# The spare jobs of the context in the scan of a two-layer decoder: most one or two steps later, the last four products in one step

## The chip, the cores and the metric

The kernel runs on all 8 cores of one Trainium2 chip, one batch element a core. Each core does the whole decoder for its 256 tokens, and the cores exchange nothing. The metric is the device time in microseconds of the slowest core; lower is better. PE is TensorE, DVE is VectorE, ACT is ScalarE, POOL is GpSimd, and SP is the engine that issues the transfers.

## The reference

The input `x` has 8 x 256 tokens of width 256, and `ctx_768` is a context of 8 x 256 tokens of width 192. Six blocks follow each other, each added to `x`; all but the last bias terms need the block before:

```
x = x + mamba(layernorm(x))              # two directions, 512 channels, 16 states
x = x + cross_attention(layernorm(x), ctx_768)
x = x + ternary_ffn(layernorm(x))
x = x + latent_attention(layernorm(x))   # 8 heads
x = x + cross_attention_2(ctx_768, layernorm(x), mask)
x = x + lowrank_ffn(layernorm(x))
```

Only the first block concerns the change. For each direction, each of the 16 states n and each of the 512 channels d, a recurrence runs over the 256 positions:

```
dA  = exp(delta * A)          # per state
dBu = delta * B * x           # per state
h   = dA * h + dBu            # over the 256 positions
y  += h * C                   # summed over the 16 states
```

The second block's keys, values and folded weights depend on the context alone, not on `x`, so they can be made while the first block runs.

## The kernel before

The kernel is written with one instruction stream per engine, in order, and semaphores between them. The mamba block holds its 512 channels as 4 chunks of 128 partitions, so that one state of one direction is one tile of 128 x 1024 numbers. Each of the 32 steps (16 states, two directions; steps 16 to 31 run backwards) handles one such tile, and five pieces of work make a step s:

- the **injection**: du_t times the step's B, scaled by ACT (`inject_turned`, L565) in 14 of the steps and by POOL (L427) in the others, then turned by 8 transposes on PE into one of two PSUM areas (`injected`, L974);
- the **decay**: four exponentials on ACT (L634) into one of four buffers. The buffer of steps 0, 4, 8, ... is printed `b_region`, that of the others `soft_region`;
- the **scan** on DVE (L1496), which needs both. Its result has four buffers too; the buffer of steps 3, 7, 11, ... is printed `soft_region` and the others `state`;
- the **readout**: times C, on POOL (L439) in 24 steps and on DVE (L1521) in steps 2, 6, 10, 14, 19, 23, 27 and 31. For the DVE's readouts PE makes a C row first (L962). There are three readout buffers, so the readout of step s waits until PE has summed step s - 3;
- the **sum** on PE: 8 transposes that accumulate the readout into y (L993), three steps behind.

In its step s PE runs, in this order: the injection of step s + 1 (after scan s - 1, whose PSUM area it reuses), the C row if step s is read out by DVE, the sum of step s - 3, and then the spare job of that step, if there is one. ACT runs in its step s: the injection of step s if it is ACT's, the copy that ends a spare job, if one is due, and the decay of step s (after scan s - 4). So ACT may run up to three steps ahead of DVE. POOL runs in its step s the injection of step s + 2 and the readout of step s - 1.

The **spare jobs** make what the second block needs from the context, in one PSUM bank (`SPARE`). Since they share that bank, each job begins on PE only when ACT has copied the job before it out (`spare_begins`, the semaphore `spare_saved`). `qb` folds the query bias, `c_turn` turns the normalized context, `k0` and `v0` are its keys and values (four products each, L934), `gq` folds the query weight into the keys (L937), `kb` is the key bias row (two products, L939), `vo` multiplies the values with the output weight (four products, L940). The table `SPARE_JOBS` gives the steps in which PE runs each product; `FILLED` is its inverse. The copy on ACT is due in the step `EMPTIED`, which is the last product's step plus `DBUF` = 4, at most 31. `c_turn` needs the normalized context `c_norm`, which ACT writes in its step 9 after DVE's `c_shift`. `du_0` and `du_1` turn the second direction's du and are not touched.

After the last step PE sums step 29, makes the first half of another product of the context (`context_keys(0)`, L1055, after `vo` has been copied), and sums steps 30 and 31. Then DVE multiplies by the gate (L1559), and from there a chain of blocks, each waiting for the one before, runs to the end.

Of the kernel before, what the change touches and what calls it, by code (L numbers as in the profile page):

```python
# [168 lines left out]
def decoder_kernel(nc, dram):  # L169
    with ExitStack() as stack:  # L170
        def sb(name, shape, dt=F32):
            return stack.enter_context(nc.sbuf_tensor(name, shape, dt))
# [64 lines left out]
        k0_t, v0_t, gq_t, vo = context_kv["k0_t"], context_kv["v0_t"], after_diag["gq_t"], after_diag["vo"]  # L237
# [3 lines left out]
        qb = sb("qb", [P, 2])  # L241
# [93 lines left out]
        def half(ap, h):  # L335
# [6 lines left out]

        SPARE_JOBS = (("du_0", (4,)), ("du_1", (6,)), ("qb", (8,)), ("c_turn", (10,)), ("k0", (12, 12, 13, 14)),
                      ("v0", (16, 16, 17, 18)), ("gq", (20, 20, 21, 22)), ("kb", (24, 24)), ("vo", (26, 26, 27, 28)))
        JOBS = [*(name for name, _ in SPARE_JOBS), "ternary"]
        FILLED = {step: (name, steps) for name, steps in SPARE_JOBS for step in steps}
        EMPTIED = {min(steps[-1] + DBUF, STEPS - 1): name for name, steps in SPARE_JOBS}

# [1532 lines left out]
```

How the kernel before makes its waits and increments, by code:

```python
        @block.sync  # L356
        def _(sp):
            sp.dma_start(x_sb[:, :, :], dram["x"].rearrange("p (t d) -> p t d", t=T)).then_inc(s["x_in"], 16)
            sp.dma_start(region["head"][:, :], dram["head"]).then_inc(s["head_in"], 16)
            sp.dma_start(region["inproj"][:, 0:IN_X], dram["inproj"][:, 0:IN_X]).then_inc(s["in_x_in"], 16)
            sp.wait_ge(s["in_x_in"], 16)
            for d in range(2):
                for lo, n in ((d * XP, XP), (2 * XP + d * DIN, DIN)):
                    sp.dma_start(region["proj"][:, lo:lo + n], dram["proj"][:, lo:lo + n]).then_inc(s[f"proj_in_{d}"], 16)
            sp.dma_start(region["inproj"][:, IN_X:2 * IN_X], dram["inproj"][:, IN_X:2 * IN_X]).then_inc(s["in_z_in"], 16)
            for d in range(2):
                sp.wait_ge(s["xdbl_saved"], d + 1)
                sp.dma_start(c_dram[d], xdbl[RANK + NSTATE:RANK + NSTATE + NPOOL, d, :]).then_inc(s["c_stored"], 16)
                sp.wait_ge(s["c_stored"], 16 * (d + 1))
                for g, (lo, hi) in enumerate(C_GROUPS):
                    src = c_dram[d:d + 1, lo:hi, :].partition_broadcast(P).rearrange("p a n l -> p (a n) l")
                    if d:
                        sp.wait_ge(s["read_pool"], hi)
                    sp.dma_start(c_rows[:, lo:hi, :], src).then_inc(c_in[g], 16)
                if d == 0:
                    sp.dma_start(region["context"][:, :], dram["context"]).then_inc(s["context_in"], 16)
```

## Time and profile before

| | us |
|---|---|
| median of 3 runs | 208.07 (207.74 to 208.42) |
| the profiled execution's own time | 206.82 |
| its span, slowest core (core 5) | 204.7 |
| spans of the 8 cores | 204.1 to 204.7 |

The profiled execution is 2.1 us longer than its span, and 1.25 us shorter than the median. Times in rows are in us from the start of the span of core 5. The 32 scans run from 30.1 us to 113.7 us; what stands before is the input projection, what stands after 115.4 us are the other five blocks.

A timeline row gives start, duration, engine, line, operation, the tile written and those read, the shape and how many instructions were merged. The bracket gives the idle time of the engine ahead of it, and what ended it. One fp32 matmul counts as two instructions in such a row, so "x4" of L934 or L940 are two products. The last instruction of a PE group overlaps the next group, so the distance from start to start is what a group costs, and its printed duration says when its result is there.

### The profile page before, as it was taken

The numbers are of one execution on the slowest core, as the hardware profiler recorded it, in microseconds if no ns is written. First come the engines' busy times: TensorE is split into PE (matmuls) and PEld (weight loads), VectorE is DVE, ScalarE is ACT, GpSimd is POOL, SyncE is SP. The second block draws the span as 40 slices with busy tenths as digits, with TensorE's granted clock in tenths as the row PEclk, the third lists the DMA queues.
The fourth block names the chain that finished last, engine by engine and source line by source line (L and its number), as shares of the span: only waits on it lengthen the run. The fifth ranks groups of instructions, "written<-read, shape, count | busy, mean of one in ns | idle before, by whom it ended". The sixth has DMA issues, their size and how long they took to land.

```text
span 204.7 us, 3539 instructions; the slowest of 8 cores (204.1 to 204.7 us)
## 1 busy us (share of the span) xinstructions
PE 185.6 (91%) x1307; PEld 143.1 (70%) x1307; DVE 149.8 (73%) x238; ACT 135.1 (66%) x326; POOL 107.1 (52%) x114
## 2 busy tenths in 40 slices
PE   7677898999897999999999999999879999969994
PEld 5455666897787788898988786676555578446573
DVE  3279459999989799999999547963796455585522
ACT  3383699994799999999979323354487234484171
POOL 1500049999999969999999941400233020062020
PEclk9999999999999999999999999999999999999999
DMA  5380499999350004000000000000000000000001
GB/s 119 73 258 18 58 241 322 355 347 305 138 131 0 2 3 120 35 0 3 0 0 3 0 0 0 5 0 0 0 3 0 2 3 0 0 0 0 3 0 51
DMA packets 2802, 13.30 MB, mean 65 GB/s; under 512 B 330, under 2 KB 994, under 8 KB 2530
## 3 DMA queue, kind: packets, MB, share of 16 engines
q1 hardware_dynamic: 2786, 13.09, 22.0%
q8 instruction: 10, 0.16, 0.3%
q14 instruction: 6, 0.05, 0.1%
HBM read 12.80 MB, written 0.29 MB: 64 GB/s over the span
## 4 chain that ended last, share of the span: by engine, by line
PE 39%; POOL 21%; DVE 13%; ACT 13%; issue 9%; DMA 3%; SPq 0%; DVEq 0%; POOLq 0%; ACTq 0%
POOL ro_region L439 13%; POOL inject L427 6%; DMA inproj_sb<-inproj_dram 3%; ACT soft_region L634 3%; PE ps L1219 3%; PE ps L993 2%; PE ps L974 2%; DVE xc_region L1452 2%; PE ps L864 2%; PE ps L1294 2%; ACT delta_region L690 2%; PE ps L1341 2%; PE ps L1077 2%; DVE x_sb L1589 2%; PE ps L860 2%
## 5 line engine op out<-in xcount | busy, mean ns | idle before, releaser
L439 POOL TENSOR_TENSOR ro_region<-state,b_region 128x1024 f32<-128x1024 f32 x20 | 47.5, 2394 | 0.7 <-DVE state L1496 0.4
L634 ACT ACTIVATE soft_region<-delta_region,a_neg 128x255 f32<-128x255 f32 x96 | 40.7, 520 | 0.0
L1496 DVE TENSOR_TENSOR_SCAN state<-soft_region,ps 128x1024 f32<-128x1024 f32 x16 | 36.0, 2273 | 2.3 <-ACT soft_region L634 1.5
L974 PE MATMUL ps<-head_sb,inject 128*128 128x128 f32 x256 | 33.9, 275 | 1.5 <-DVE state L1496 1.1
L993 PE MATMUL ps<-head_sb,ro_region 128*128 128x128 f32 x256 | 33.5, 274 | 0.2 <-POOL ro_region L439 0.2
L974 PEld LDWEIGHTS ps<-head_sb,inject 128*128 128x128 f32 x256 | 28.7, 141 | 6.2 <-issue 3.8
L993 PEld LDWEIGHTS ps<-head_sb,ro_region 128*128 128x128 f32 x256 | 28.5, 141 | 3.2 <-issue 2.0
L427 POOL TENSOR_SCALAR inject<-inproj_sb,bt 128x512 f32<-128x512 f32 x34 | 23.3, 707 | 0.1
L481 POOL TENSOR_TENSOR x_sb<-x_sb,rows 128x512 f32<-128x512 f32 x4 | 5.2, 1294 | 33.3 <-DVE ro_region L1571 19.2
L1496 DVE TENSOR_TENSOR_SCAN state<-b_region,ps 128x1024 f32<-128x1024 f32 (+1 forms) x9 | 18.3, 2038 | 0.8 <-PE ps L974 0.7
L565 ACT ACTIVATE inject<-inproj_sb,bt 128x512 f32<-128x512 f32 x28 | 18.9, 736 | 0.0
L819 PE MATMUL ps<-ones 128*128 128x256 bf16 x110 | 16.1, 297 | 2.5 <-DVE xc_region L1452 1.5
L1496 DVE TENSOR_TENSOR_SCAN soft_region<-soft_region,ps 128x1024 f32<-128x1024 f32 x8 | 18.1, 2263 | 0.0
L819 PEld LDWEIGHTS ps<-ones 128*128 128x128 bf16 x110 | 11.2, 106 | 6.7 <-DVE xc_region L1452 2.2
L634 ACT ACTIVATE b_region<-delta_region,a_neg 128x255 f32<-128x255 f32 x32 | 13.8, 519 | 0.0
L657 ACT ACTIVATE var_sb<-moments_sb,eps_c 128x1 f32<-128x1 f32 x10 | 3.0, 297 | 16.3 <-DVE moments_sb L1580 16.3
L1452 DVE SCALAR_TENSOR_TENSOR xc_region<-ps,head_sb,xc_region 128x256 f32<-128x256 f32 x24 | 9.6, 478 | 3.9 <-ACT xc_region L533 3.9
L414 POOL TENSOR_SCALAR inject<-inproj_sb,bt 128x256 f32<-128x256 f32 x4 | 1.9, 478 | 19.2 <-DVE inproj_sb L1467 19.2
L439 POOL TENSOR_TENSOR ro_region<-soft_region,b_region 128x1024 f32<-128x1024 f32 x4 | 9.4, 2362 | 2.1 <-PE ps L993 2.1
L517 POOL TENSOR_SCALAR delta_region<-delta_region,rinv_sb 128x512 f32<-128x512 f32 x4 | 2.7, 692 | 13.7 <-DVE rinv_sb L1692 13.7
L1219 PE MATMUL ps<-head_sb,delta_region 128*128 128x128 f32 x48 | 7.3, 284 | 2.7 <-POOL delta_region L517 1.4
L690 ACT ACTIVATE delta_region<-ps,negm 128x256 f32<-128x256 f32 x16 | 7.4, 482 | 3.5 <-DVE negm L1678 3.4
(279 smaller groups left out, 349.5 us busy)
## 6 DMA issues: line engine op xcount, KB each, us to landing
layers_sb<-layers_dram SPq DMA_DIRECT2D x1, 4072.0 KB, 30.4
context_sb<-context_dram SPq DMA_DIRECT2D x1, 2517.0 KB, 19.0
b_region<-c_scratch SPq DMA_DIRECT2D x2, 768.0 KB, 8.0
inproj_sb<-inproj_dram SPq DMA_DIRECT2D x2, 512.0 KB, 6.8
b_region<-c_scratch SPq DMA_DIRECT2D x2, 512.0 KB, 6.3
proj_sb<-proj_dram SPq DMA_DIRECT2D x2, 256.0 KB, 4.3
b_region<-c_scratch SPq DMA_DIRECT2D x2, 256.0 KB, 4.6
rows<-rows_dram SPq DMA_DIRECT2D x1, 512.0 KB, 30.2
```

Of the source, the lines that this page charges most:

```text
L427: last = pool.tensor_scalar(inject[:, step % INJ, :].rearrange("p (t e) -> p t e", t=T)[:, t, :], du_t[d][:, t, :], bt[:, d, t, n:n + 1], ...
L439: pool.tensor_tensor(chunks(readout[:, step % RO, :]), chunks(state[step % HBUF]), c_rows[:, n:n + 1, :].broadcast_to([P, CH, SEQ]), ALU.m ...
L481: pool.tensor_tensor(x_sb[:, :, :], x_sb[:, :, :], row(name).unsqueeze(1).broadcast_to([P, T, DM]), ALU.add).then_inc(s["x_biased"], 1)
L565: return act.activation(dst, src, ACT.Copy, scale=scale)
L634: last = act.activation(chunks(decay[step % DBUF])[:, c, lo:hi], chunks(delta[d])[:, c, lo:hi], ACT.Exp, scale=a_neg[:, d, at:at + 1])
L690: act.activation(pexp_of(quad)[:, r * keys:(r + 1) * keys], sp[:, r * keys:(r + 1) * keys], ACT.Exp, scale=scale, bias=negm_of(quad)[:, r: ...
L819: pe.matmul(bank[:, 0:SEQ], spin[:, 0:P], spin, start=True, stop=True, skip_group_check=True)
L974: last = pe.transpose(INJECT[step % 2][:, c * SEQ + t * P:c * SEQ + (t + 1) * P], inject[:, step % INJ, t * DIN + c * P:t * DIN + (c + 1) ...
L993: last = pe.matmul(half(Y, t)[:, c * P:(c + 1) * P], chunks(readout[:, step % RO, :])[:, c, t * P:(t + 1) * P], ident[:, :], start=False, ...
L1219: last = pe.transpose(turned_in(quad)[:, at:at + P], pexp_of(quad)[:, r * keys + kc * P:r * keys + (kc + 1) * P], ident[:, :])
L1452: dve.scalar_tensor_tensor(out=xc[d][:, c + i, :], in0=xpad[c + i][:, at:at + SEQ], scalar=tap, in1=xc[d][:, c + i, :], op0=ALU.mult, op1= ...
L1496: dve.tensor_tensor_scan(state[step % HBUF][:, lo:hi][:, way], decay[step % DBUF][:, lo:hi][:, way], INJECT[step % 2][:, lo:hi][:, way], 0 ...
```

## The change

Only the table of steps changes. `qb` and `c_turn` go one step later, `k0`, `v0`, `gq` and `kb` two steps later, and the four products of `vo`, which stood in steps 26, 26, 27 and 28, all stand in step 28. By the rule of `EMPTIED` ACT's copies move too: `qb` from step 12 to 13, `c_turn` from 14 to 15, `k0` from 18 to 20, `v0` from 22 to 24, `gq` from 26 to 28, `kb` from 28 to 30; that of `vo` stays in step 31. No instruction is added or removed, and DVE, POOL and SP keep their order.

```diff
-        SPARE_JOBS = (("du_0", (4,)), ("du_1", (6,)), ("qb", (8,)), ("c_turn", (10,)), ("k0", (12, 12, 13, 14)),
-                      ("v0", (16, 16, 17, 18)), ("gq", (20, 20, 21, 22)), ("kb", (24, 24)), ("vo", (26, 26, 27, 28)))
+        SPARE_JOBS = (("du_0", (4,)), ("du_1", (6,)), ("qb", (9,)), ("c_turn", (11,)), ("k0", (14, 14, 15, 16)),
+                      ("v0", (18, 18, 19, 20)), ("gq", (22, 22, 23, 24)), ("kb", (26, 26)), ("vo", (28, 28, 28, 28)))
```

On PE, around the first products of `k0` (L934), the order before is that of step 12: the injection of step 13, the sum of step 9, the two products, which wait for ACT's copy of `c_turn`, and behind them the injection of step 14.

```order
L974 MATMUL ps<-head_sb,inject 128x128 [waits scanned,inject_act]
L974 MATMUL ps<-head_sb,inject 128x128 x7
L993 MATMUL ps<-head_sb,ro_region 128x128 [waits read_pool]
L993 MATMUL ps<-head_sb,ro_region 128x128 x7
L934 MATMUL ps<-c_t,context_sb 128x256 [waits spare_saved]
L934 MATMUL ps<-c_t,context_sb 128x256
L974 MATMUL ps<-head_sb,inject 128x128 [waits scanned,inject_pool]
```

Now they stand in step 14, behind the injection of step 15, the C row of step 14 (L962) and the sum of step 11, and ahead of the injection of step 16.

```order
L974 MATMUL ps<-head_sb,inject 128x128 [waits scanned,inject_act]
L974 MATMUL ps<-head_sb,inject 128x128 x7
L962 MATMUL ps<-xdbl,head_sb 128x256 [waits read_dve]
L993 MATMUL ps<-head_sb,ro_region 128x128 [waits read_pool]
L993 MATMUL ps<-head_sb,ro_region 128x128 x7
L934 MATMUL ps<-c_t,context_sb 128x256 [waits spare_saved]
L934 MATMUL ps<-c_t,context_sb 128x256
L974 MATMUL ps<-head_sb,inject 128x128 [waits scanned,inject_pool]
```

The wait moved two PE steps back, while the copy that it waits for moved one ACT step back. On ACT, in its steps 11 to 15, the difference is this (`qb` and `bkv_twice` are the copies of the job `qb`, `c_t` those of `c_turn`; L634 are decays, L565 injections):

```order
 L565 ACTIVATE inject<-inproj_sb,bt 128x512 x2
 L634 ACTIVATE soft_region<-delta_region,a_neg 128x255 x4
+L634 ACTIVATE b_region<-delta_region,a_neg 128x255 x4
+L565 ACTIVATE inject<-inproj_sb,bt 128x512 x2
 L562 ACTIVATE qb<-ps,context_sb 128x1 x2
 L562 ACTIVATE bkv_twice<-ps 128x1
-L634 ACTIVATE b_region<-delta_region,a_neg 128x255 x4
+L634 ACTIVATE soft_region<-delta_region,a_neg 128x255 x8
 L565 ACTIVATE inject<-inproj_sb,bt 128x512 x2
-L634 ACTIVATE soft_region<-delta_region,a_neg 128x255 x4
 L562 ACTIVATE c_t<-ps,context_sb 128x256
 L562 ACTIVATE c_t<-ps,context_sb 64x256
```

The copies of `c_turn` now stand behind the decay of step 14 and the injection of step 15, directly ahead of the decay of step 15. On PE near the end of the scan, behind the place of the two products of `kb` (L939), the difference is this (L940 are the products of `vo`, L962 is the C row of step 27):

```order
 L974 MATMUL ps<-head_sb,inject 128x128 x8
 L993 MATMUL ps<-head_sb,ro_region 128x128 x8
-L940 MATMUL ps<-context_sb,context_kv 128x256 x2
-L974 MATMUL ps<-head_sb,inject 128x128 x8
-L962 MATMUL ps<-xdbl,head_sb 128x256
-L993 MATMUL ps<-head_sb,ro_region 128x128 x8
-L940 MATMUL ps<-context_sb,context_kv 128x256
-L974 MATMUL ps<-head_sb,inject 128x128 x8
-L993 MATMUL ps<-head_sb,ro_region 128x128 x8
-L940 MATMUL ps<-context_sb,context_kv 128x256
+L940 MATMUL ps<-context_sb,context_kv 128x256 x4
 L974 MATMUL ps<-head_sb,inject 128x128 x8
```

What is printed as taken out are steps 26 to 28 as they interleaved. The injections, sums and the C row are still there, without products between them: `kb` now stands in step 26, where the first two products of `vo` stood, step 27 has none, and all four products of `vo` stand in step 28, between the sum of step 25 and the injection of step 30.

## Rows read from the trace of the kernel before

**Rows 1.** The page: the span of the slowest core.

```profile
span 204.7 us, 3539 instructions; the slowest of 8 cores (204.1 to 204.7 us)
```

**Rows 2.** Stretches: start:end, length, busy time and instructions by engine, granted clock.

```profile
core 5: us, PE busy (x) PEld busy (x) DVE busy (x) ACT busy (x) POOL busy (x), PEclk, DMA share, GB/s
53.00:75.50 22.50, 20.33 (x160) 17.46 (x159) 20.31 (x14) 22.50 (x55) 20.22 (x16) 1.00 0.16 41
75.50:98.00 22.50, 22.50 (x171) 19.51 (x169) 22.11 (x13) 22.50 (x54) 22.44 (x17) 1.00 0.12 36
98.00:115.40 17.40, 17.05 (x129) 14.33 (x126) 16.95 (x10) 14.79 (x30) 17.40 (x13) 1.00 0.00 1
```

**Rows 3.** Who waited for whom, whole span: total, times, longest.

```profile
ACT c_norm L562 <- DVE c_shift L1545: 4.2, 1, 4.2
...
POOL ro_region L439 <- PE ps L993: 2.3, 3, 1.8
```

**Rows 4.** Timeline of ACT: copies of `c_turn`, decays of steps 15 and 30.

```profile
64.73 1.93 ACT L562 ACTIVATE c_t<-ps,context_sb 128x256 f32<-128x256 f32 x4
...
69.37 1.73 ACT L634 ACTIVATE soft_region<-delta_region,a_neg 128x255 f32<-128x255 f32 x4
...
104.40 1.75 ACT L634 ACTIVATE soft_region<-delta_region,a_neg 128x255 f32<-128x255 f32 x4
```

**Rows 5.** Timeline of DVE: scans 10, 14, 15, 18, 20, and 29 with 30.

```profile
58.16 2.29 DVE L1496 TENSOR_TENSOR_SCAN state<-soft_region,ps 128x1024 f32<-128x1024 f32 x1 [0.70 <-PE ps L974]
...
69.16 2.29 DVE L1496 TENSOR_TENSOR_SCAN state<-soft_region,ps 128x1024 f32<-128x1024 f32 x1 [1.03 <-ACT soft_region L634]
71.37 2.28 DVE L1496 TENSOR_TENSOR_SCAN soft_region<-soft_region,ps 128x1024 f32<-128x1024 f32 x1
...
79.33 2.29 DVE L1496 TENSOR_TENSOR_SCAN state<-soft_region,ps 128x1024 f32<-128x1024 f32 x1 [0.16 <-issue]
...
84.04 2.29 DVE L1496 TENSOR_TENSOR_SCAN state<-b_region,ps 128x1024 f32<-128x1024 f32 x1 [0.23 <-PE ps L974]
...
107.04 4.45 DVE L1496 TENSOR_TENSOR_SCAN state<-soft_region,ps 128x1024 f32<-128x1024 f32 x2
```

**Rows 6.** Timeline of POOL: readout of step 15, and those of steps 28 to 30.

```profile
75.56 2.37 POOL L439 TENSOR_TENSOR ro_region<-soft_region,b_region 128x1024 f32<-128x1024 f32 x1 [1.76 <-PE ps L993]
...
108.28 7.06 POOL L439 TENSOR_TENSOR ro_region<-state,b_region 128x1024 f32<-128x1024 f32 x3
```

**Rows 7.** Timeline of PE: first products of `k0`, injection 27, steps 27 to 29, the end.

```profile
66.71 1.32 PE L934 MATMUL ps<-c_t,context_sb 128*128 128x256 f32 x4 [1.32 <-ACT c_t L562]
...
99.62 1.06 PE L974 MATMUL ps<-head_sb,inject 128*128 128x128 f32 x8
...
102.26 1.03 PE L974 MATMUL ps<-head_sb,inject 128*128 128x128 f32 x8
103.23 0.69 PE L962 MATMUL ps<-xdbl,head_sb 32*128 32x256 f32 x2
103.85 1.09 PE L993 MATMUL ps<-head_sb,ro_region 128*128 128x128 f32 x8
104.78 0.60 PE L940 MATMUL ps<-context_sb,context_kv 128*128 128x256 f32 x2
105.22 1.03 PE L974 MATMUL ps<-head_sb,inject 128*128 128x128 f32 x8
106.09 1.04 PE L993 MATMUL ps<-head_sb,ro_region 128*128 128x128 f32 x8
106.97 0.60 PE L940 MATMUL ps<-context_sb,context_kv 128*128 128x256 f32 x2
107.40 1.03 PE L974 MATMUL ps<-head_sb,inject 128*128 128x128 f32 x8
...
114.00 1.22 PE L1055 MATMUL ps<-context_sb,c_t 128*128 128x256 f32 x4
115.39 1.97 PE L993 MATMUL ps<-head_sb,ro_region 128*128 128x128 f32 x16 [0.17 <-POOL ro_region L439]
```

## The prediction

> **What bounds the kernel now.** I read the stretches first. The whole difference must arise in the scan, because nothing behind it is moved, and there is no single bound there: from 75.5 to 98.0 us PE is busy 22.50 of 22.50 us, DVE 22.11, ACT 22.50 and POOL 22.44 [rows 2]. What can be won is idle time, and it stands in the stretch before, from 53.0 to 75.5 us, where DVE has 2.19 us of it (22.50 - 20.31), POOL 2.28 and PE 2.17, while ACT has none [rows 2].
>
> The list of waits and the timelines tell where it comes from. ACT waits 4.2 us for `c_shift` at its step 9 [rows 3] and works without a gap afterwards. It reaches the copies of `c_turn` only at 64.73 us [rows 4]. PE has been standing at the first products of `k0` for 1.32 us by 66.71 us [rows 7]. Behind them on PE's queue are the injection of step 14, so that scan 14 comes 1.03 us late [rows 5], and the sums of steps 10 to 12. (The row of scan 14 names ACT; but decay 14 follows the copies on ACT, 64.73 + 1.93, and takes 1.73 us as decay 15 does, so it was done by 68.4 us [rows 4].) POOL's readout of step 15 needs the sum of step 12 and waits 1.76 us for it [rows 6], three quarters of the 2.3 us that POOL loses so in the whole run [rows 3]. From 75.56 us POOL then works nearly without a gap [rows 2] to 115.34 us (108.28 + 7.06) [rows 6], and the sum of step 30, the first piece of the tail, starts at 115.39 us, when POOL's last readout is there [rows 6, 7].
>
> **The change part by part.** All times are for the profiled execution: a span of 204.7 us [rows 1] and an own time of 206.82 us, 1.25 us under the median of 208.07 us. I take the difference from the rows and put it on the median. 0.3% of it, about what a measurement can tell from no change, is 0.62 us.
>
> *`c_turn` and `k0`.* ACT has no gap before decay 15 [rows 2], and the same work stands ahead of that decay in both orders (`qb` and `c_turn` change places with decays 12 to 14). So decay 15 still ends at 69.37 + 1.73 = 71.10 us [rows 4], and the copies of `c_turn`, now right ahead of it, at about 69.5 us. PE now asks for them in step 14. Scan 13 ends 1.03 us before scan 14 started, at 68.1 us; the injection of step 15 can start then, and injection, C row and sum take 0.97 + 0.62 + 0.93 us (103.23 - 102.26, 103.85 - 103.23, 104.78 - 103.85 [rows 7]), so PE arrives at about 70.7 us. The wait is gone, with 1.2 us to spare.
>
> What is late next on DVE is decay 15: scan 14 gains its 1.03 us, but scan 15 starts at 71.1 instead of 71.37 us [rows 5]. Of the stall 0.27 us remain as gain. `qb` does the same in small: scan 10 waited 0.70 us for an injection that stood behind it [rows 5], but ACT's decay 11 sets scan 11, so that this is inside the 0.27.
>
> On PE the sum of step 12 now follows at 70.7 us + two products of `k0` (1.2, from the 1.32 us of their row) + injection (0.87 = 106.09 - 105.22) = 72.8 us, its result is there 1.04 us later, and POOL's readout of step 15 can start at about 73.9 instead of 75.56 us [rows 6, 7]. POOL gains 1.6 us.
>
> *`v0` to `kb`.* They fill other steps of a PE that has no idle time there, so they cost nothing by themselves; their cover is the time between two scans, about 2.2 us (half of the 4.45 us of two [rows 5]), which holds one injection, one sum and up to one product. Two idle spots of DVE stood behind such jobs or behind what they delayed: 0.16 us at scan 18 (injection 18 came behind two products of `v0`) and 0.23 us at scan 20 [rows 5]. With PE over a microsecond earlier I take both as gone. DVE's gain from there is 0.27 + 0.16 + 0.23 = 0.66 us, between 0.27 (both stay) and 0.8 us (the starts of scans 18 and 20 lie a little farther from the scans before them than the printed idle time).
>
> *`vo` in one step.* Four products cost 4 x 0.43 = 1.72 us (105.22 - 104.78 gives 0.44, 107.40 - 106.97 gives 0.43 [rows 7]) where one stood. Behind them on PE's queue wait the injection of step 30, the sum of step 26 and all that follows. For the end I add up PE from the injection of step 27 to the sum of step 30: five injections 4 x 0.87 + 0.97, seven sums 4 x 0.87 + 0.97 + 2 x 0.93 (the larger values beside a C row), two C rows 2 x 0.62, `kb` 0.86, `vo` 1.72, `context_keys(0)` 1.2 [rows 7]: 15.8 us. The injection of step 27 started at 99.62 us, when scan 25 was done [rows 7]; now that is 0.66 us earlier. 99.62 - 0.66 + 15.8 = 114.76 us against 115.39 us. PE thus works through to the end without a gap; before, the same stretch held 0.86 us less work and about as much idle time.
>
> Are the others in time for that? The sum of step 26 ends PE's first 10.5 us, at 109.5 us, so POOL's readout of step 29 starts at 109.6 instead of 110.6 us (108.28 + 7.06/3): 0.6 of POOL's 1.6 us are lost again, and its last readout ends at 114.3 us, before PE asks for it. Scan 30 is held by its injection about 0.1 us, which the end doesn't feel. ACT's copy of `kb`, now in its step 30, follows what ended at 104.40 us [rows 4]; PE asks for it at 105.8 us. `vo` lands at 107.7 us, 0.1 us later than before (106.97 + 0.60 [rows 7]), and decay 31, which follows its copy, is still done about a microsecond ahead of scan 31.
>
> The sum: the tail starts 0.63 to 0.7 us earlier, and behind it every block waits for the one before, so all of it arrives. I take 0.7 us: 206.82 - 0.7 = 206.1 us for the profiled execution, 208.07 - 0.7 = 207.35 us for the median.
>
> **The rivals.** *POOL was the bound, and its whole gain arrives.* For it: POOL's row without a gap, and that the tail started on POOL's last readout. Against it: my sum for PE, which is full in the last stretches. If PE's groups run closer than I added up, the gain is up to 1.6 us: 206.5 us. It decides whether the readout of step 29 waits for the sum of step 26. The Trainium skill speaks for this one (page "Perfetto Trace Analysis", section "Identifying the Most-Contended Engine"): the engine with the highest occupancy is to be taken as the bound, and TensorE's matmul busy time is no measure, its weight loads are a better one. By that PE, with 19.51 of 22.50 us of weight loads [rows 2], would have room, POOL would bind, and the time would be 206.5 us. I go by the start-to-start distances of PE's groups instead, which leave no room.
>
> *ACT keeps it all.* ACT had no gap either. If scan 15 gains only 0.2 us and the idle spots at scans 18 and 20 come back because DVE still waits there, the tail starts 0.2 to 0.3 us earlier: 207.8 us, no difference that can be told.
>
> *The end turns slower.* The mechanism is PE's last 16 us: they get 0.86 us more work (`kb`'s two products come in, all four of `vo` stay). It fits only into idle time that PE has there now, in waits for scans and for POOL's readouts. If those waits stay, because the readouts of steps 28 to 30 come no earlier, or because ACT's copy of `kb` comes more than 1 us late and holds all four products, the 0.86 us lie on top: 208.9 us. It decides when POOL's gain at step 15 is under about 0.3 us. Against it stand the 1.6 us.
>
> That the change doesn't do what it says is excluded by the order of the instructions.
>
> **How the numbers follow.** Forecast (gain of 0.45 to 0.95 us, 207.35 us): 0.50. POOL's whole gain (206.5 us): 0.17. ACT keeps it (207.8 us): 0.23. Slower (208.9 us): 0.10. The forecast lies close to the 0.62 us that can be told, so I give it two thirds faster and one third within. Faster: 0.33 + 0.17 = 0.50; within: 0.17 + 0.22 + 0.02 = 0.41; slower: 0.01 + 0.08 = 0.09. The range goes from POOL's full gain, 206.5 us, to no gain and a little scatter, 208.2 us; outside are the slower case and the far half of the POOL case.
>
> **What would show it.** Right: no idle time of PE at the first products of `k0`; scan 15 at about 71.1 us, directly behind decay 15; POOL's readout of step 15 at 73.5 to 74 us; no idle time at scans 18 and 20; PE without a gap from the injection of step 27 to the sum of step 30, which starts at about 114.7 us; a short wait of POOL for PE at the readout of step 29. Wrong: a new wait of PE for ACT at `c_turn`, `gq` or `vo`, or a tail that starts at POOL's readout again. A small wait at `c_turn` (for ACT's copy of `qb`) would cost nothing, since scan 13 is over 1 us away.

## The result, and the profile after the change

The changed kernel takes 206.93 us (median of 8 runs; the 7 that are compared take 206.45 to 207.11) against 207.94 us (207.29 to 208.42, 8 runs) of the kernel before in the same comparison: a ratio of 0.9954, 95% interval 0.9934 to 0.9974. That is 0.96 us less, between 0.54 and 1.37 us. The prediction was 207.35 us, a gain of 0.7 us. Runs of a slower state, most with cores at a mean granted clock of 0.82 to 0.92, are left out of the comparisons and tables here: one of the 8 above, a few others, and seven of the nine of the kernel with the keys moved below, for which it stays open whether the moved products lower the clock.

The slowest core sets the time, and start and end of a run vary between cores. The changed kernel's page gives spans from 203.1 to 204.8 us for the 8 cores, that of before 204.1 to 204.7 us [rows 1]:

```profile
span 204.8 us, 3539 instructions; the slowest of 8 cores (203.1 to 204.8 us)
```

So I split each core's span at two events: the start of scan 7 on DVE (at about 48 us, ahead of everything that is moved) and the start of the sum of step 30 on PE (L993 behind L1055). Between them lies the **stage**, behind them the **tail**. The next two fences give the start of scan 7, from the timeline of DVE of the kernel before (core 5) and of the changed one (core 7).

```profile
48.41 2.26 DVE L1496 TENSOR_TENSOR_SCAN soft_region<-soft_region,ps 128x1024 f32<-128x1024 f32 x1
```

```profile
48.23 2.26 DVE L1496 TENSOR_TENSOR_SCAN soft_region<-soft_region,ps 128x1024 f32<-128x1024 f32 x1
...
70.96 2.29 DVE L1496 TENSOR_TENSOR_SCAN soft_region<-soft_region,ps 128x1024 f32<-128x1024 f32 x1 [1.05 <-ACT soft_region L634]
...
78.69 2.26 DVE L1496 TENSOR_TENSOR_SCAN state<-soft_region,ps 128x1024 f32<-128x1024 f32 x1
...
83.04 2.28 DVE L1496 TENSOR_TENSOR_SCAN state<-b_region,ps 128x1024 f32<-128x1024 f32 x1
...
106.03 4.64 DVE L1496 TENSOR_TENSOR_SCAN state<-soft_region,ps 128x1024 f32<-128x1024 f32 x2
```

The idle time ahead of scan 14 is gone, and so are those ahead of scans 18 and 20 [rows 5]. In their place stands one wait of 1.05 us at scan 15, for decay 15. The pair of scans 29 and 30 takes 4.64 instead of 4.45 us: scan 30 is held by 0.2 us. On ACT the copies of `c_turn` now stand directly ahead of decay 15 (timeline of ACT, same core):

```profile
67.39 1.93 ACT L562 ACTIVATE c_t<-ps,context_sb 128x256 f32<-128x256 f32 x4
69.20 1.73 ACT L634 ACTIVATE soft_region<-delta_region,a_neg 128x255 f32<-128x255 f32 x4
```

PE finds them done. The first products of `k0` have no idle time in front (before: 1.32 us [rows 7]). `c_turn` itself (L827) now waits 0.30 us for ACT's copy of `qb`. From the injection of step 19, at 78.92 us, PE's rows carry no idle time up to the end of the scan (timeline of PE):

```profile
63.12 0.66 PE L827 MATMUL ps<-head_sb,c_norm 128*128 128x128 f32 x4 [0.30 <-ACT bkv_twice L562]
...
70.38 1.22 PE L934 MATMUL ps<-c_t,context_sb 128*128 128x256 f32 x4
...
78.92 1.07 PE L974 MATMUL ps<-head_sb,inject 128*128 128x128 f32 x8 [0.27 <-DVE state L1496]
...
98.62 1.06 PE L974 MATMUL ps<-head_sb,inject 128*128 128x128 f32 x8
...
105.52 1.90 PE L940 MATMUL ps<-context_sb,context_kv 128*128 128x256 f32 x8
...
113.28 1.22 PE L1055 MATMUL ps<-context_sb,c_t 128*128 128x256 f32 x4
114.43 1.97 PE L993 MATMUL ps<-head_sb,ro_region 128*128 128x128 f32 x16
```

POOL waits less at the readout of step 15, and anew at that of step 29 (timeline of POOL):

```profile
73.65 2.38 POOL L439 TENSOR_TENSOR ro_region<-soft_region,b_region 128x1024 f32<-128x1024 f32 x1 [0.61 <-PE ps L993]
...
109.32 4.71 POOL L439 TENSOR_TENSOR ro_region<-state,b_region 128x1024 f32<-128x1024 f32 x2 [0.46 <-PE ps L993]
```

Its last readout ends at 109.32 + 4.71 = 114.03 us, 0.40 us before PE begins sum 30; before, PE waited for it [rows 6, 7]. The stretches say the same (columns as in rows 2):

```profile
53.00:75.50 22.50, 21.19 (x170) 18.30 (x167) 20.54 (x14) 22.50 (x54) 21.88 (x16) 1.00 0.14 36
75.50:98.00 22.50, 21.82 (x163) 18.53 (x162) 22.50 (x13) 22.50 (x53) 22.44 (x18) 1.00 0.11 37
98.00:115.40 17.40, 17.40 (x133) 15.29 (x132) 16.07 (x10) 14.65 (x30) 16.94 (x14) 1.00 0.00 1
```

In the last stretch PE is full (before 17.05 us) and POOL is not (before 17.40 us) [rows 2].

Stage and tail, in us, from the profile of each kernel (stage: mean of the eight cores, single cores lie within 0.08 us of it; tail: range, with a second one where some cores lie a microsecond apart):

| kernel | stage | tail |
|---|---|---|
| before | 66.96 | 89.3 to 89.5 |
| changed | 66.13 | 89.3 to 89.5; two cores 90.3 to 90.4 |
| late_only | 67.01 | 89.2 to 89.4; three cores 90.2 to 90.4 |
| early_only | 66.36 | 89.3 to 89.4 |
| before_norm11 | 64.59 | 89.2 to 89.3; two cores 90.3 |
| after_norm11 | 64.67 | 89.3 to 89.4; two cores 90.3 to 90.4 |
| before_spin | 67.00 | 89.3 to 89.4; two cores 90.3 to 90.4 |
| after_spin | 66.99 | 89.3 to 89.5; one core 90.2 |
| vo_split | 66.12 | 90.4 to 90.6; three cores 91.4 |
| keys_late_timed | 65.77 | 90.4 to 90.5; one core 91.4 |
| after_warm | 66.12 | 89.3 to 89.4 on all cores |
| norm11_warm | 64.68 | 89.2 to 89.4 on all cores |

The whole difference that the profiles show, 0.83 us, arises in the stage, as forecast. What is left of the 0.96 us is inside the interval, and the two values of the tail (explained below) scatter the time of single runs by a microsecond.

### The profile page after: what moved, and what is told of

Same layout as the page of the kernel before. It is cut to its first block, busy times and chain, and to the rows that moved or that the text cites. A ratio compares the mean times of both kernels' runs of the same rounds, so it can differ in the third digit from the quotient of the medians.

```text
span 204.8 us, 3539 instructions; the slowest of 8 cores (203.1 to 204.8 us)
## 1 busy us (share of the span) xinstructions
PE 186.5 (91%) x1307; PEld 144.7 (71%) x1307; DVE 149.3 (73%) x238; ACT 135.1 (66%) x326; POOL 107.2 (52%) x114
## 4 chain that ended last, share of the span: by engine, by line
PE 57%; DVE 16%; ACT 11%; POOL 8%; DMA 3%; issue 3%; SPq 0%; DVEq 0%; ACTq 0%; POOLq 0%
PE ps L993 8%; PE ps L974 8%; DVE state L1496 5%; POOL ro_region L439 4%; PE ps L1219 3%; DMA inproj_sb<-inproj_dram 3%; ACT soft_region L634 2%; DVE xc_region L1452 2%; PE ps L864 2%; PE ps L1294 2%; ACT delta_region L690 2%; POOL inject L427 2%; PE ps L1341 2%; PE ps L1077 2%; PE ps L934 2%
## 5 line engine op out<-in xcount | busy, mean ns | idle before, releaser
L634 ACT ACTIVATE soft_region<-delta_region,a_neg 128x255 f32<-128x255 f32 x96 | 40.5, 517 | 0.0
L993 PE MATMUL ps<-head_sb,ro_region 128*128 128x128 f32 x256 | 33.3, 274 | 0.0
L993 PEld LDWEIGHTS ps<-head_sb,ro_region 128*128 128x128 f32 x256 | 28.5, 141 | 2.7 <-issue 2.7
L565 ACT ACTIVATE inject<-inproj_sb,bt 128x512 f32<-128x512 f32 x28 | 18.8, 732 | 0.0
L634 ACT ACTIVATE b_region<-delta_region,a_neg 128x255 f32<-128x255 f32 x32 | 13.8, 516 | 0.0
L1219 PE MATMUL ps<-head_sb,delta_region 128*128 128x128 f32 x48 | 8.0, 306 | 2.7 <-POOL delta_region L517 1.4
```

The source lines that it names most:

```text
L565: return act.activation(dst, src, ACT.Copy, scale=scale)
L634: last = act.activation(chunks(decay[step % DBUF])[:, c, lo:hi], chunks(delta[d])[:, c, lo:hi], ACT.Exp, scale=a_neg[:, d, at:at + 1])
L993: last = pe.matmul(half(Y, t)[:, c * P:(c + 1) * P], chunks(readout[:, step % RO, :])[:, c, t * P:(t + 1) * P], ident[:, :], start=False, ...
L1219: last = pe.transpose(turned_in(quad)[:, at:at + P], pexp_of(quad)[:, r * keys + kc * P:r * keys + (kc + 1) * P], ident[:, :])
```

## The experiments

The theory: the early moves (`c_turn` and `k0`) bring the gain; the late ones (`kb`, `vo`) cost nothing; the end of the stage goes over from POOL to PE; and what holds the rest back is decay 15 on ACT. The rivals were POOL as the bound, ACT keeping everything, and a cost at the end.

**The late half alone**, on the table of before.

```diff
-("kb", (24, 24)), ("vo", (26, 26, 27, 28))
+("kb", (26, 26)), ("vo", (28, 28, 28, 28))
```

> Only the end of the table is changed: kb in step 26 and the four products of vo in step 28; the jobs up to gq stay where they were before. My theory: the block of four neither gains nor costs by itself, since PE's last 16 us had about 0.9 us of idle time, which takes in the 0.86 us of work that come in: the sum of step 30 starts 0 to 0.1 us later than before, time 207.9 to 208.1 us where before has 207.9 us. Rival (the end turns slower): the 0.86 us lie on top, 208.8 us. Rival (the block is what gains): about 207.0 us, as the whole change.

Measured: 207.99 us, ratio 0.9993 (0.9964 to 1.0021), stage 67.01 us. All stalls of before are there (timelines of DVE, PE and POOL, core 2), and a new one of PE ahead of injection 27:

```profile
69.36 2.29 DVE L1496 TENSOR_TENSOR_SCAN state<-soft_region,ps 128x1024 f32<-128x1024 f32 x1 [1.03 <-ACT soft_region L634]
...
66.92 1.33 PE L934 MATMUL ps<-c_t,context_sb 128*128 128x256 f32 x4 [1.32 <-ACT c_t L562]
...
99.83 1.07 PE L974 MATMUL ps<-head_sb,inject 128*128 128x128 f32 x8 [0.86 <-DVE state L1496]
...
115.66 1.97 PE L993 MATMUL ps<-head_sb,ro_region 128*128 128x128 f32 x16
...
75.77 2.38 POOL L439 TENSOR_TENSOR ro_region<-soft_region,b_region 128x1024 f32<-128x1024 f32 x1 [1.77 <-PE ps L993]
```

The 0.86 us are the time of the two products of `kb`, which no longer stand there; PE spends it on waiting for scan 25, and gets the products two steps later. From injection 27 to sum 30 it takes 115.66 - 99.83 = 15.83 us with them; before, it took 115.39 - 99.62 = 15.77 us [rows 7] without them, so the idle time that it had there took them in. So the late half neither gains nor costs, even without the gain at step 15.

**The early half alone.** Here `k0` and `v0` had to be packed closer to fit ahead of `gq`.

```diff
-("qb", (8,)), ("c_turn", (10,)), ("k0", (12, 12, 13, 14)), ("v0", (16, 16, 17, 18))
+("qb", (9,)), ("c_turn", (11,)), ("k0", (14, 14, 15, 15)), ("v0", (17, 17, 18, 18))
```

> Only the jobs up to v0 are moved: qb 9, c_turn 11, k0 in 14, 14, 15, 15, v0 in 17, 17, 18, 18; gq, kb and vo stay where they were before. My theory: the wait of PE at k0 is the cause, so most of the gain is here: scan 15 about 0.2 to 0.3 us and POOL's readout of step 15 about 1.6 us earlier, as in the changed kernel; the idle spots of DVE at scans 18 to 20 stay, since v0 comes with two products in one step there, and the sum of step 30 starts about 0.5 us earlier than before (0.7 to 0.8 in the changed kernel). Time about 207.4 us where before has 207.9. Rival (the gain comes from the jobs behind): 207.9 us.

Measured: 207.18 us, ratio 0.9943 (0.9916 to 0.9969), stage 66.36 us: 0.60 of the 0.83 us. Scan 15 has the wait of the changed kernel. Scan 20 has a wait that the changed kernel does not have (timelines of DVE, ACT, PE and POOL, core 2, scan 7 at 48.68 us):

```profile
71.38 2.29 DVE L1496 TENSOR_TENSOR_SCAN soft_region<-soft_region,ps 128x1024 f32<-128x1024 f32 x1 [1.04 <-ACT soft_region L634]
...
84.21 2.29 DVE L1496 TENSOR_TENSOR_SCAN state<-b_region,ps 128x1024 f32<-128x1024 f32 x1 [0.65 <-ACT soft_region L634]
...
80.80 1.73 ACT L634 ACTIVATE b_region<-delta_region,a_neg 128x255 f32<-128x255 f32 x4
...
83.02 1.09 PE L974 MATMUL ps<-head_sb,inject 128*128 128x128 f32 x8
...
99.79 1.07 PE L974 MATMUL ps<-head_sb,inject 128*128 128x128 f32 x8 [0.18 <-DVE state L1496]
...
115.08 1.97 PE L993 MATMUL ps<-head_sb,ro_region 128*128 128x128 f32 x16
...
107.45 7.03 POOL L439 TENSOR_TENSOR ro_region<-state,b_region 128x1024 f32<-128x1024 f32 x3
```

The row of scan 20 names ACT, but decay 20 was done at 80.80 + 1.73 = 82.53 us. What came last is PE's injection of step 20, done at 83.02 + 1.09 = 84.11 us; it stands behind the products of `v0`, two in step 17 and two in step 18. By that DVE's gain is nearly lost: injection 27 starts 99.79 - 48.68 = 51.11 us after scan 7, against 51.21 us before. The gain of this kernel comes through POOL, whose last three readouts start 58.77 us after scan 7, against 59.87 us before [rows 6]; they end 0.60 us ahead of sum 30, so that PE no longer waits for POOL there. Which of the moves that this kernel lacks brings the missing 0.23 us was not tried one by one.

**The cause behind the cause.** ACT works without a gap from 53 us to 106 us because it has stood 4.2 us for `c_shift` before [rows 3]. In both kernels I moved that copy (`c_norm`) two of ACT's steps later.

```diff
-                if step == 9:
+                if step == 11:
```

> The changed kernel with ACT's normalization of the context (c_norm) in its step 11 instead of step 9, so that ACT's 4.2 us wait for c_shift goes. My theory: ACT's lateness behind that wait is what held scan 9, scan 11 and, with the change, scan 15 (1.05 us). Without it scans 9, 11 and 15 start behind the scans before them, which adds 2 us on DVE; POOL, which then has no wait left, sets the end: the sum of step 30 starts 1.2 to 1.4 us earlier than in the changed kernel, about 205.6 us where the changed kernel has 206.9. Rival (PE's own work at the end is the bound, whatever comes before): no further gain, 206.9 us.

> The kernel before, with c_norm in ACT's step 11 and the table of steps as it was. My theory: PE's wait at k0 was only the echo of ACT's wait at step 9. With that gone, ACT has copied c_turn before PE asks for it, and the old table does as well as the new one: POOL sets the end in both, within 0.1 to 0.3 us of the changed kernel with the same edit, about 205.7 us. Rival (the table itself gains, by spreading PE's work): it stays 0.7 us or more behind the changed kernel with this edit.

Measured: 205.06 us, ratio 0.9852 (0.9813 to 0.9890), and 205.76 us, ratio 0.9880 (0.9837 to 0.9924); stages of 64.67 and 64.59 us. In the changed kernel with the edit, core 2 (scan 7 starts at 48.31 us), ACT's copy carries no wait, scans 14 and 15 follow each other, and POOL's last three readouts run together up to 105.90 + 7.01 = 112.91 us, where PE has just arrived (timelines of ACT, DVE, POOL and PE):

```profile
53.13 0.98 ACT L562 ACTIVATE c_norm<-context_sb,c_shift,c_rstd_sb 128x192 f32<-128x192 f32 x2
...
64.46 4.47 DVE L1496 TENSOR_TENSOR_SCAN state<-soft_region,ps 128x1024 f32<-128x1024 f32 x2
68.86 2.28 DVE L1496 TENSOR_TENSOR_SCAN soft_region<-soft_region,ps 128x1024 f32<-128x1024 f32 x1
...
105.90 7.01 POOL L439 TENSOR_TENSOR ro_region<-state,b_region 128x1024 f32<-128x1024 f32 x3
...
113.00 1.97 PE L993 MATMUL ps<-head_sb,ro_region 128*128 128x128 f32 x16
```

Without ACT's wait the old table does as well as the new one (64.59 against 64.67 us). The medians lie 0.70 us apart the other way, as the rival would have it; but their intervals overlap and the tails scatter by a microsecond, so the stages decide. The change thus recovers a third (0.83 of 2.4 us) of what one wait of ACT in its step 9 costs.

**Is PE the bound at the end?** Eight filling products (`keep_warm`, some 0.87 us of PE time, nothing uses them) in step 29, in both kernels. They write the bank of the C rows, so they begin when DVE's readout of step 27 has read it; they stand behind the sum of step 26 and ahead of the injection of step 31.

```diff
+                if step == 29:
+                    pe.wait_ge(s["read_dve"], made_before(28, True))
+                    keep_warm(8, CB)
```

> The changed kernel with eight extra small matmuls on PE in step 29 (8 x 0.11 us, 0.9 us of PE time that nothing reads). The stage is counted from the start of scan 7 to the start of the sum of step 30: 66.96 us before, 66.13 us in the changed kernel, on all cores within 0.05 us. My theory: PE works through to the sum of step 30 without a gap, so that every bit of added work arrives: 67.0 us, 0.9 more. Rival (POOL's last readouts are the bound): they end 0.4 us before PE is ready for them, so 0.9 us more on PE would show as well, but a bound on POOL alone would show 0 to 0.2 us.

> The kernel before with the same eight extra matmuls in step 29. My theory: PE has about 0.9 us of idle time between the injection of step 27 and the sum of step 30, which takes them in: the stage from scan 7 to the sum of step 30 stays at 67.0 us (0 to 0.2 more). Rival (PE's work at the end lies on top in the old order too, the case in which the block of four would have cost 0.9 us): 67.9 us.

Measured: stages of 66.99 and 67.00 us. The same 0.87 us cost the changed kernel 0.86 us and the kernel before 0.04 us. Timeline of PE, core 2 of the changed kernel with the filling (scan 7 at 47.18 us), and of the kernel before with it (scan 7 at 48.47 us):

```profile
107.87 1.04 PE L819 MATMUL ps<-ones 128*128 128x256 bf16 x8
108.75 1.04 PE L974 MATMUL ps<-head_sb,inject 128*128 128x128 f32 x8
...
114.17 1.96 PE L993 MATMUL ps<-head_sb,ro_region 128*128 128x128 f32 x16
```

```profile
109.21 1.04 PE L819 MATMUL ps<-ones 128*128 128x256 bf16 x8
...
115.50 1.97 PE L993 MATMUL ps<-head_sb,ro_region 128*128 128x128 f32 x16
```

So the end is PE's in the changed kernel and was not before.

**The four products of `vo` spread again**, two of them to the steps behind, on the changed kernel.

```diff
-("vo", (28, 28, 28, 28))
+("vo", (28, 28, 29, 30))
```

> The changed kernel with the products of vo in steps 28, 28, 29 and 30 instead of all in step 28. My theory: PE's total at the end is the same, so the sum of step 30 starts where it does in the changed kernel (stage 66.1 us), but vo lands 3.4 us later, at about 111 us, and ACT's decay of step 31 stands behind its copy: scan 31 starts 2.5 us late, the last sum 0.9 us, and the gate and the ternary scale on ACT behind it 1.2 us or more, so 0.9 to 1.5 us slower in all than the changed kernel. Rival (the block holds up POOL's readout of step 29 and costs its 0.46 us of wait): 0 to 0.4 us faster.

Measured: 207.57 us; stage 66.12 us, unchanged, tail 90.4 to 90.6 us on the cores without the extra microsecond, 1.1 us longer than that of the changed kernel. `vo` is copied later, decay 31 stands behind that copy on ACT, and scan 31 waits for it (timelines of ACT and DVE, core 0):

```profile
110.73 0.60 ACT L562 ACTIVATE xc_region<-ps 128x512 f32<-128x512 f32 x1 [5.10 <-PE ps L940]
111.22 1.69 ACT L634 ACTIVATE soft_region<-delta_region,a_neg 128x255 f32<-128x255 f32 x4
...
112.95 2.29 DVE L1496 TENSOR_TENSOR_SCAN soft_region<-soft_region,ps 128x1024 f32<-128x1024 f32 x1 [2.68 <-ACT soft_region L634]
```

With the jobs this late, the block of four in one step pays off against this spreading: ACT's last copy, and the last decay behind it, are done in time for scan 31.

**1.15 us of PE's work taken from behind the scan**: the two products of `context_keys(0)` (L1055) moved behind the output projection, the last products of the first block.

```diff
-            pe.wait_ge(s["spare_saved"], job("vo") + 1)
-            context_keys(0)
             sum_step(STEPS - 2)
...
+            context_keys(0)
             context_keys(1).then_inc(s["k1c_mm"], 1)
```

> The changed kernel with context_keys(0), 1.16 us of PE work between the sums of steps 29 and 30, moved directly ahead of context_keys(1), behind the output projection. My theory: PE was the last by 0.35 to 0.4 us only, then POOL's last readout is: stage 65.75 us instead of 66.13. The tail pays for it, since ACT's copy of these keys and the turned rows behind them on PE come 0.6 to 1.1 us later: 89.9 to 90.4 us instead of 89.3, so 0.3 to 0.7 us slower in all. Rival (POOL sets the end already): stage unchanged.

> The same edit as in keys_late (the two products of context_keys(0) directly ahead of context_keys(1), behind the first products of the mix), now timed in rounds, since of its three executions two to all eight cores ran at a granted clock of about 0.92 and only two cores of the profiled one could be read. If that was chance, as it was in single executions of the other kernels: stage from scan 7 to sum 30 of 65.8 us, 0.35 us shorter than in the changed kernel, a tail about a microsecond longer for the sum of step 31 and the keys, spans of 204.3 to 204.6 us and a time 0.2 to 0.6 us above that of the changed kernel, so 206.9 to 207.6 us, no difference from the kernel before that can be told. If the moved products cause the lower clock: again most cores near 212 us in every execution, with the clock low from the end of the scan on.

Measured, in both profiles: stage 65.77 us, 0.36 us shorter. In the second: tail 90.4 to 90.5 us on seven cores, 1.1 us longer; 207.71 and 208.08 us, a little above the 206.9 to 207.6 us expected, so nothing is won. The sum of step 30 now waits for POOL (timelines of PE and POOL, core 2):

```profile
114.05 1.97 PE L993 MATMUL ps<-head_sb,ro_region 128*128 128x128 f32 x16 [0.64 <-POOL ro_region L439]
...
109.29 4.71 POOL L439 TENSOR_TENSOR ro_region<-state,b_region 128x1024 f32<-128x1024 f32 x2 [0.46 <-PE ps L993]
```

Of the 1.15 us only 0.36 shorten the stage, about the 0.40 us by which POOL had been early. POOL is the next bound.

**The long tails.** On cores 0 and 7 of the changed kernel's profile the tail is a microsecond longer. The first fence shows four stretches of core 7 and, as its last row, one of core 4 (columns as in rows 2, the clock is the third number from the end); the second one the timeline of PE on core 7:

```profile
182.00:183.00 1.00, 0.74 (x4) 0.77 (x5) 1.00 (x1) 0.93 (x4) 1.00 (x3) 0.64 0.00 0
183.00:184.00 1.00, 1.00 (x7) 1.00 (x6) 0.29 (x2) 0.00 (x0) 1.00 (x2) 0.50 0.00 0
184.00:185.00 1.00, 1.00 (x6) 1.00 (x6) 0.76 (x2) 0.60 (x1) 0.79 (x2) 0.50 0.00 0
185.00:186.00 1.00, 1.00 (x7) 0.70 (x7) 0.42 (x2) 0.10 (x1) 0.00 (x0) 0.66 0.00 0
...
183.00:184.00 1.00, 0.90 (x8) 0.50 (x6) 0.76 (x4) 0.60 (x1) 1.00 (x3) 1.00 0.00 0
```

```profile
178.20 1.05 PE L819 MATMUL ps<-ones 128*128 128x256 bf16 x8
180.64 1.32 PE L1219 MATMUL ps<-head_sb,delta_region 128*128 128x128 f32 x8 [1.39 <-POOL delta_region L517]
182.26 1.93 PE L1219 MATMUL ps<-head_sb,delta_region 128*128 128x128 f32 x8 [0.31 <-ACT b_region L690]
```

The granted clock falls from 1.00 (2.4 GHz) to 0.50 (1.2 GHz) for some 3.4 us, about 2 us after PE has stood idle for 1.39 us behind eight filling products; the eight transposes at 182.26 us take 1.93 us, against 1.32 us of the eight before them. Core 4 has the same idle time, 1.40 us, and keeps its clock. Each of the 16 cores with a long tail in the table shows such a fall in this place, and no other core does. So I filled the idle time, in the changed kernel and in the one with the moved copy:

```diff
-                        keep_warm(3 if quad < PAIRS else 8, turned_in(quad))
+                        keep_warm(3 if quad < PAIRS else 19, turned_in(quad))
```

> In the profile of the changed kernel, cores 0 and 7 have a tail about 1.0 us longer than the other six, and on core 7 PE's granted clock falls to 0.50 at about 182.4 us for three microseconds, after PE has stood idle for 1.39 us (to 180.64 us) behind eight filling products (L819) in the latent attention. This kernel is the changed one with 19 filling products there instead of 8, some 1.2 us more of PE work inside that idle time; nothing else changes. If the idle time is what lets the clock fall: the tail from sum 30 to the end is 89.3 to 89.5 us on all eight cores, the clock 1.00 from 179 to 186 us on all, and the time, which the slowest core sets, 0.3 to 0.8 us below that of the changed kernel: 206.1 to 206.6 us, ratio to the kernel before 0.991 to 0.994. If the fall has nothing to do with that idle time: still one to four cores with a tail of 90.3 us, and the time of the changed kernel, 206.9 us. If the longer filling delays the turning of the weights behind it: every tail longer, by up to 0.3 us. The stage from scan 7 to sum 30 stays at 66.1 us in any case.

> Both edits together, the copy of the normalized context on ACT in step 11 instead of 9 (after_norm11: stage 64.67 us, 205.06 us) and 19 instead of 8 filling products in the latent attention. They lie in different stages, so they should add: stage 64.6 to 64.7 us, tail 89.2 to 89.5 us on all cores, 204.4 to 204.8 us, ratio to the kernel before 0.982 to 0.985. If the filling does nothing for the clock: 205.0 us, as after_norm11.

Measured: 206.02 us (205.56 to 206.26, 6 runs), ratio 0.9930 (0.9905 to 0.9956); and 204.77 us (204.36 to 204.84, 4 runs), ratio 0.9869 (0.9841 to 0.9898). The tail is 89.2 to 89.4 us on all cores of both, and no core of these ten runs has a mean granted clock under 0.997, where cores with the long tail show 0.992; of the eleven runs of before beside them only two have no core at 0.992 or lower. Timeline of PE, core 0 of the first:

```profile
178.62 2.25 PE L819 MATMUL ps<-ones 128*128 128x256 bf16 x19
181.07 1.32 PE L1219 MATMUL ps<-head_sb,delta_region 128*128 128x128 f32 x8 [0.20 <-POOL delta_region L517]
182.70 1.23 PE L1219 MATMUL ps<-head_sb,delta_region 128*128 128x128 f32 x8 [0.31 <-ACT b_region L690]
```

So without this idle time the clock keeps up; with it, it falls on some cores, and what picks them is not shown. The first was expected at 206.1 to 206.6 us and came out just under that, the second at 204.4 to 204.8 us; its ratio came out a little above the one expected. The version with both edits beats the kernel before and the changed one, and its median is the lowest of all; from after_norm11 alone it can't be told apart.

## Why the prediction was right, step by step

Times counted from scan 7 (48.41 us before, 48.23 us after), so that the start of the run drops out:

| event | before | after | gain | predicted |
|---|---|---|---|---|
| scan 15 | 22.96 | 22.73 | 0.23 | 0.27 |
| POOL's readout 15 | 27.15 | 25.42 | 1.73 | 1.6 |
| scan 18 | 30.92 | 30.46 | 0.46 | 0.43 |
| scan 20 | 35.63 | 34.81 | 0.82 | 0.66 |
| injection 27 | 51.21 | 50.39 | 0.82 | 0.66 |
| sum 30 | 66.98 | 66.20 | 0.78 | 0.63 |

*`c_turn` and `k0`.* Right. Decay 15 ends at 69.20 + 1.73 - 48.23 = 22.70 us, before at 22.69 us: ACT gave nothing, and scan 15 stands directly behind its decay.

*`v0` to `kb`.* Right in kind: the idle spots are gone. The term that is mis-sized most is scan 20 (those of scans 15 and 18 are off by -0.04 and 0.07 us). I took the printed 0.23 us; from scan 18 to scan 20 it is 84.04 - 79.33 = 4.71 us before and 83.04 - 78.69 = 4.35 us after, so 0.36 us. This is the uncertainty that the prediction named for its upper bound of 0.8 us.

*`vo` in one step.* Right. From injection 27 to sum 30 PE needs 114.43 - 98.62 = 15.81 us, added up as 15.8 us. The wait of POOL at readout 29 is 0.46 us (0.6 predicted), its last readout ends 0.40 us ahead of PE, and scan 30 is held by 0.2 us (0.1 predicted). The stretch without a gap is longer than I said: it begins at injection 19, 35.5 us before sum 30. The small wait at `c_turn`, 0.30 us, costs nothing, as said: PE is at `k0` in time.

*POOL was the bound.* Fell. Its 1.73 us reach only as far as the readout of step 29, which waits for PE; after_spin shows PE at the end, keys_late shows POOL 0.36 us behind it. In the last stretch PE's weight loads leave 2.11 of 17.40 us free, and still filling PE by 0.87 us costs 0.86 us. What the page "Perfetto Trace Analysis" of the Trainium skill says (section "Identifying the Most-Contended Engine", take the engine of the highest occupancy, and weight loads for TensorE) would have kept POOL (16.94 us) as the bound of that stretch; the runs decide against it. The prediction's 19.51 us of weight loads belong to the stretch before, where that rule names ACT (22.50 us) and not POOL (22.44 us) [rows 2].

*ACT keeps it all.* Fell: scans 18 and 20 have no idle time. But early_only shows how near it was: there an idle time of 0.65 us came back at scan 20, through PE's injection and not through ACT, and DVE kept only 0.10 us of its gain at injection 27.

*The end turns slower.* Fell, but its condition was wrong. I let it decide when POOL gains under 0.3 us. In late_only POOL gains nothing, and the late half still costs only 0.05 us; in before_spin POOL gains nothing either, and 0.87 us of PE work that is added, not moved, costs 0.04 us. So PE's idle time in its last 16 us takes up work whether POOL gains or not: there PE waited because it was early, and it waits less when it has more to do.

## What to carry to other kernels

When four engines are full at once, look for the last long wait ahead of the full stretch, and mend that: the wait of 4.2 us for `c_shift` was worth 2.4 us, and reordering its followers recovered 0.8 of that. Whether an engine binds is asked cheaply by giving it a known piece of idle work: 0.87 us cost 0.86 us where PE bound and 0.04 us where it did not. If the median scatters by a microsecond, compare stages between two events on every core instead of whole spans.

## What the runs showed of the hardware

TensorE's granted clock can fall to 0.50 for some 3.4 us, about 2 us after idle time of 1.4 us, on some cores and runs and not on others with the same rows (cores 7 and 4 above), which makes the tail 1.0 us longer. With 0.20 us of idle time in that place it did not happen in ten runs of eight cores. The clock can fall elsewhere too: core 7 of late_only is at 0.50 from 10 to 13 us, after PE had waited 1.71 us for a transfer, and its scan 7 starts at 50.87 us, where that of core 2 starts at 48.61 us. I had expected one clock for the whole program, since the profile of before shows 1.00 in all its stretches that I read [rows 2].
